# Routing weights: from SBUF rows by DMA, the first two by TensorE, and more unread products

**Profiler page.** One profiled execution on the slowest core, in us unless ns is written; L12 is line 12 of the kernel. 1 busy time (PEld: TensorE's weight loads), 2 busy tenths in 40 slices (PEclk: granted clock), 3 DMA queues, 4 the chain that ended last, 5 costly groups with the idle time before them and its releaser, 6 DMA issues. The chain is left out here.

```text
span 616.9 us, 7107 instructions; the slowest of 8 cores (593.8 to 616.9 us)
## 1 busy us (share of the span) xinstructions
PE 516.6 (84%) x2150; PEld 351.6 (57%) x2150; DVE 403.7 (65%) x975; ACT 296.8 (48%) x505; POOL 283.6 (46%) x259
## 2 busy tenths in 40 slices
PE   6899899999889899999829982897587987896686
PEld 4787678888545667776414330353265864544464
DVE  5436675466344556773289899999948866755454
ACT  3512466655330366764855783346426545223143
POOL 3131044455453254673359796969504552100125
PEclk9757768888667789999968996897788999788879
DMA  8570142232001042432024212312022310000041
GB/s 174 123 176 1 58 133 75 87 104 102 1 1 35 16 161 84 128 99 69 1 73 137 85 60 65 114 57 86 2 69 68 105 34 1 0 2 1 0 119 37
DMA packets 36890, 42.27 MB, mean 69 GB/s; under 512 B 14367, under 2 KB 21788, under 8 KB 36852
## 3 DMA queue, kind: packets, MB, share of 16 engines
q1 hardware_dynamic: 36852, 41.82, 23.6%
HBM read 41.10 MB, written 0.70 MB: 68 GB/s over the span
## 5 line engine op out<-in xcount | busy, mean ns | idle before, releaser
L935 POOL TENSOR_TENSOR mlp_hl<-mlp_h,mlp_hh 128x512 fp32r<-128x512 f32 x95 | 122.1, 1286 | 128.1 <-ACT mlp_hh L879 128.0
L879 ACT ACTIVATE mlp_hh<-mlp_h 128x512 fp32r<-128x512 f32 x95 | 59.9, 631 | 68.1 <-PE bank L953 48.2
L951 PE MATMUL bank<-mlp_xh,f_hi 128*128 128x512 f32 x182 | 82.1, 451 | 11.6 <-DVE mlp_h L812 6.3
L1850 POOL TENSOR_TENSOR ssm_dbu<-ssm_du,ssm_bs 128x512 f32<-128x512 f32 x64 | 80.6, 1287 | 14.4 <-DVE ssm_st L1788 8.6
L800 DVE SCALAR_TENSOR_TENSOR bank<-bank,bu_sb,mlp_sil 128x512 f32<-128x512 f32 x64 | 48.4, 757 | 54.5 <-ACT mlp_sil L891 32.4
L2060 PE MATMUL bank<-ssm_sc,ident 128*128 128x512 f32 x128 | 67.6, 659 | 13.5 <-POOL ssm_sc L1860 11.8
L952 PE MATMUL bank<-mlp_xl,f_hi 128*128 128x512 f32 x182 | 77.7, 427 | 0.0
L953 PE MATMUL bank<-mlp_xh,f_lo 128*128 128x512 f32 x182 | 77.3, 425 | 0.0
L1060 PE MATMUL bank<-minus_half,identb 128*128 128x256 bf16 x364 | 66.4, 335 | 3.2 <-POOLq L409 2.3
L812 DVE TENSOR_TENSOR mlp_h<-bank,mlp_wb 128x512 f32<-128x512 f32 x88 | 60.8, 691 | 11.0 <-issue 5.3
L1955 ACT ACTIVATE bank<-ssm_delta,ssm_negA 128x512 f32<-128x512 f32 x64 | 42.8, 686 | 41.4 <-DVE ssm_st L1788 36.0
(11 more groups left out here) (452 smaller groups left out, 907.3 us busy)
## 6 DMA issues: line engine op xcount, KB each, us to landing
mlp_wb<-mlp_rows SPq DMA_DIRECT2D x128, 128.0 KB, 2.9
ssm_bs<-ssm_rows SPq DMA_DIRECT2D x16, 512.0 KB, 3.6
mlp_wb<-mlp_rows SPq DMA_DIRECT2D x24, 256.0 KB, 3.4
ssm_cs<-ssm_rows SPq DMA_DIRECT2D x7, 256.0 KB, 4.3
st<-in_L_ffn_w SPq DMA_DIRECT2D x3, 512.0 KB, 5.2
st<-in_L_ffn_Wg SPq DMA_DIRECT2D x2, 512.0 KB, 7.3
st<-in_L_ffn_Wu SPq DMA_DIRECT2D x2, 512.0 KB, 9.1
st<-in_L_ffn_Wd SPq DMA_DIRECT2D x2, 512.0 KB, 6.3
```

The costliest lines, as they stand in the source:

```text
L879: nc.scalar.activation(D["hh"][:, b, :], D["h"][:, b, :], ACT.Copy).then_inc(m_hh, 1)
L935: nc.gpsimd.tensor_tensor(D["hl"][:, b, :], D["h"][:, b, :], D["hh"][:, b, :].bitcast(FP32), ALU.subtract).then_inc(m_hl, 1)
L951: nc.tensor.matmul(dst, weights(k, q, 0), hi, start=start, stop=False)
L1850: G.tensor_tensor(D["dbu"][:, u % DBU_RING, :], D["du"][c % 2][:, blk, :], D["bs"][:, g % 2, n % GROUP, :], ALU.mult).then_inc(s_dbu, 1)
```

**Timings so far.**

| what | value |
|---|---|
| time, median of 3 runs | 610.34 us (609.92 to 614.84) |
| the profiled execution | 618.61 us; slowest core's span 616.9 us |
| spans of the cores | 593.8 to 616.9 us |
| PE busy | 516.6 us, 84% |
| DVE, ACT, POOL busy | 403.7, 296.8, 283.6 us |
| unread products L1060 | x364, 66.4 us busy as PE |
| broadcasts of 128 KB, L698 | x128, median 2.9 us to landing |
| broadcasts of 256 KB, L701 | x24, median 3.4 us to landing |

**Reference program.**

```python
# kind 0 (L0_ffn), w_full [T, 32]: top-8 sigmoid affinities, normalised, zero elsewhere
gate = silu(jnp.einsum('th,ehi->eti', x, Wg) + bg[:, None, :])
up = jnp.einsum('th,ehi->eti', x, Wu) + bu[:, None, :]
down = jnp.einsum('eti,eih->eth', gate * up, Wd) + bd[:, None, :]
routed = jnp.einsum('te,eth->th', w_full, down)
```

**Change tried.** It does four things. The store to DRAM is dropped: broadcasts read the row of `wT` in SBUF. In kind 1, for the first group, the first two experts' weights are spread by TensorE (`cast`) and copied to `wb` by ScalarE. More `keep_busy` products are issued in all layers. Loads of ScalarE's Silu table are placed ahead of the last step of the opening instead of at the block's start.

```diff
@@ mlp_sync
                 e.wait_ge(m_wT, t + 1)
-                e.dma_start(mlp_rows[j % 2, 0:E, :], wT[j % 2][0:E, :]).then_inc(m_sent, 16)
-                e.wait_ge(m_sent, 16 * (t + 1))
                 if j == 0:
                     e.wait_ge(phase_done, 4 * phase)
-                for q in range(m.routed):
+                for q in range(m.casts if j == 0 else 0, m.routed):
...
-                            e.dma_start(wb[half * I0:(half + 1) * I0, b, :], row(mlp_rows[j % 2, 2 * q + half]).to_broadcast([I0, W])
+                            e.dma_start(wb[half * I0:(half + 1) * I0, b, :], wT[j % 2][2 * q + half:2 * q + half + 1, None, :].to_broadcast([1, I0, W])
...
-                        e.dma_start(wb[:, b, :], row(mlp_rows[j % 2, q]).to_broadcast([P, W])).then_inc(m_row[b], 16)
+                        e.dma_start(wb[:, b, :], wT[j % 2][q:q + 1, None, :].to_broadcast([1, P, W])).then_inc(m_row[b], 16)
@@ mlp_scalar
-            if m.kind == 0 or m.sups == 1:
-                nc.scalar.preload_act_table(ACT.Silu)
+            for q in range(m.casts):
+                e.wait_ge(m_cast, m.cast0 + q + 1)
+                nc.scalar.activation(D["wb"][:, q, :], CAST[q][:, :], ACT.Copy).then_inc(m_row[q], m.per_row)
@@ mlp_tensor
+            def cast(q):
+                for k in range(SUP):
+                    last = nc.tensor.matmul(CAST[q][:, k * P:(k + 1) * P], D["rest"][:, k, q:q + 1].to_broadcast([P, P]), ident[:, :],
+                                            start=True, stop=True)
+                last.then_inc(m_cast, 1)
...
                     e.wait_ge(m_w, t + 1)
+                    if m.kind == 1 and m.sups == 1:
+                        cast(0)
+                        cast(1)
...
+            if m.kind == 1 and m.sups > 1:
+                e.wait_ge(m_w, m.sup0 + 1)
+                cast(0)
@@ gate, after its product; back and wide, ahead of their waits, for the first group
+                if m.sups > 1 and j == 0 and q == 0:
+                    cast(1)
+                if j == 0 and q in (2, 3):
+                    if q == 2:
+                        e.wait_ge(m_row[0], m.row0 + m.per_row)
+                    keep_busy(banks[5], 8 if q == 2 else 4)
+                if j == 0 and 0 < q < 3:
+                    keep_busy(banks[5], 4)
@@ examples of the products added in the other layers
-            keep_busy(IDLE_IN[n], 6 if n == 1 else 3)
+            keep_busy(IDLE_IN[n], 7 if n == 1 else 5)
...
-                    keep_busy(idle, 12 if i else 20)
+                    keep_busy(idle, 15 if i else 30)
...
-            keep_busy(banks[3], 20)
+            keep_busy(banks[3], 30)
@@ end of the layers ahead of a routed layer, ScalarE
-            opening(2, 4, 7)
+            opening(2, 4)
+            nc.scalar.preload_act_table(ACT.Silu)
+            opening(7)
```

More of the change, by code:

```diff
@@ L524, in build @@
         m_wT = sem("m_wT")
+        m_cast = sem("m_cast")
         m_nb = sem("m_nb")
@@ L545, in result_bank @@
             return banks[5] if par else YB
+        CAST = banks[5:7]
         def first(j):
@@ L571, in __init__ @@
                 self.sup0 = NSUP * len(calls)
+                self.casts = 2 if kind else 0
+                self.cast0 = 2 * sum(c == 1 for c in calls)
                 self.exp0 = NSUP * sum(c == 1 for c in calls)
@@ L938, in mlp_pool, with keep_busy @@
             mlp_order(m, "gpsimd", prep, ((0, front),), nothing, (), nothing)
+        def keep_busy(bank, units):
+            for _ in range(units):
+                nc.tensor.matmul(bank[:, 0:2 * P], identb[:, :], minus_half[:, :].bitcast(BF16), start=True, stop=True)
         def mlp_tensor(e, m, ln0, opening=None):
@@ L1018, in back @@
                 b = m.buffer(par, q)
+                if q == 0 and m.kind == 1:
+                    e.wait_ge(m_row[0], m.row0 + m.per_row)
+                    e.wait_ge(m_row[1], m.row0 + m.per_row)
                 if q == 0 and not first(j):
@@ L1022, in back @@
                         e.wait_ge(r_power, len(POWER_BATCHES))
+                if j == 0 and q < 2:
+                    keep_busy(banks[5], 4)
                 e.wait_ge(m_hl, mm + (CREDIT + 1))
@@ L1056, in build @@
         SUMS = banks[1][:, 8:8 + 6 * ROUNDS].rearrange("p (n x) -> p n x", n=ROUNDS)
-        def keep_busy(bank, units):
-            for _ in range(units):
-                nc.tensor.matmul(bank[:, 0:2 * P], identb[:, :], minus_half[:, :].bitcast(BF16), start=True, stop=True)
         IDLE_IN = [banks[5], banks[5], banks[0], banks[0]] + [banks[2]] * (ROUNDS - 4)
@@ L1085, in power_sum @@
             if n > 1:
-                keep_busy(IDLE_IN[n], 3)
+                keep_busy(IDLE_IN[n], 4)
         def power_next(e, n):
@@ L1368, in lin_scalar @@
             power_roots(e)
+            S.preload_act_table(ACT.Silu)
             opening(7)
@@ L1456, in todo @@
                 if tau == LIN_DEPTH + 1:
+                    keep_busy(banks[2], 8)
                     rows_tensor(e)
@@ L1461, in todo @@
                     opening(1)
+                    keep_busy(banks[2], 4)
             unrolled(LIN_DEPTH, todo)
@@ L1468, in lin_tensor @@
             power_sum(e, 10)
-            keep_busy(banks[2], 12)
+            keep_busy(banks[2], 14)
             opening(7)
@@ L1573, in rnn_scalar @@
             rnn_turns((2, 1), stage, lambda tau: hi_scalar(e, 2, tau - 1) if 1 <= tau <= 3 else None)
-            opening(2, 3, 7)
+            opening(2, 3)
+            nc.scalar.preload_act_table(ACT.Silu)
+            opening(7)
         def rnn_tensor(e, ln0, opening):
@@ L1614, in rnn_tensor @@
                 last.then_inc(r_out, 1)
-            keep_busy(idle, 12)
+            keep_busy(idle, 22)
             opening(1)
-            keep_busy(banks[6], 3)
+            keep_busy(banks[6], 4)
             opening(3)
-            keep_busy(banks[6], 12)
+            keep_busy(banks[6], 16)
             opening(7)
@@ L2449, in mid @@
                 S.activation(D["oT"][:, b % 2, :], SB[0][:, 2 * P:4 * P], ACT.Copy).then_inc(g_oTused, 1)
+                if b == CIG - 1:
+                    S.preload_act_table(ACT.Sqrt)
             def squares(b):
@@ L2453, in squares @@
                 S.activation(D["sq"][:, b], D["hc"][:, b], ACT.Square).then_inc(g_sq, 1)
-                if b == CIG - 2:
-                    S.preload_act_table(ACT.Sqrt)
             ml_order(weights, mid, nothing, squares)
@@ L2467, in ml_tensor @@
             T.transpose(banks[7][:, 0:2], D["brows"][:, :], ident[0:2, 0:2]).then_inc(g_bias, 1)
-            keep_busy(banks[6], 20)
+            keep_busy(banks[6], 28)
             for i in range(NSUP):
@@ L2473, in ml_tensor @@
                 last.then_inc(xn_turned, 1)
-                keep_busy(banks[6], 5)
+                keep_busy(banks[6], 8)
             e.wait_ge(xT_ready, ln0 + NSUP)
@@ L2498, in ml_tensor @@
             e.wait_ge(g_rows, 2)
+            keep_busy(banks[1], 16)
             e.wait_ge(g_local, 3)
@@ L2504, in ml_tensor @@
             e.wait_ge(g_b0used, PRES)
-            keep_busy(banks[3], 8)
+            keep_busy(banks[3], 14)
             e.wait_ge(g_vkused, CHUNKS // 2)
@@ L2508, in ml_tensor @@
                 e.wait_ge(g_rows, 7 + turn)
+                if turn:
+                    keep_busy(banks[3], 3)
                 for c in range(c0, CGROUPS):
@@ L2555, in mid @@
                 u, k = CIG + b, b % 2
-                keep_busy(TB, 3)
+                keep_busy(TB, 5)
                 e.wait_ge(g_c, b + 1)
@@ L2575, in back @@
                 last.then_inc(g_o, 1)
-            keep_busy(banks[7], 14)
+            keep_busy(banks[7], 18)
             e.wait_ge(g_chain, 20)
@@ L2588, in ml_tensor @@
             last.then_inc(g_turn, 1)
-            keep_busy(banks[3], 4)
+            keep_busy(banks[3], 7)
             e.wait_ge(g_y, 2)
@@ L2594, in ml_tensor @@
             last.then_inc(g_down, 1)
-            keep_busy(banks[3], 20)
+            keep_busy(banks[3], 30)
             opening(1)
-            keep_busy(banks[3], 3)
+            keep_busy(banks[3], 5)
             opening(3)
-            keep_busy(banks[3], 16)
+            keep_busy(banks[3], 22)
             opening(7)
```

**Predicted.** TensorE was taken to bound the two wide expert blocks. Savings of 3 us (last block), 3.6 (wide blocks), 2 (first narrow block) and 1 (unread products) sum to 9.6: 601 us, range 590 to 612.

**Effect.** The edit cost 76.5% of the run time.

The changed kernel takes 1077.92 us (1076.06 to 1081.59, 4 runs) beside 610.13 us before: a ratio of 1.765, 95% interval 1.750 to 1.780. The profiled execution took 1076.24 us; its slowest core's span is 1074.5 us, and the cores lie between 1066.3 and 1074.5 us. They now hardly differ.

The account below looks back on a forecast made before the run.

Parts of the forecast that it names:

- without the trip I take 1.8 us, in each wide block: At each wide block's first pair: without the DRAM trip, 1.8 us saved of VectorE's 1.83 us idle; 3.6 in all.
- The rival: All copies of a row read one SBUF partition; 64 pairs at 3.74 us take 239 us, about 680 us total; chance 0.17.
- pairs no longer overlap: In the wide blocks, within the one-partition rival: each pair takes 3.74 us, 64 pairs 239 us where about 166 are used.
- Dropping the trip to DRAM: At the opening of the two wide blocks: VectorE's wait for the first pair shrinks by 1.8 us each, 3.6 together.
- The casts and table loads: Last block's first weights stand near 589, 3 us saved; first narrow block's table load moves ahead, weights come earlier, 2 us.
- The unread products: They fill gaps and may hold the clock, but some delay dependent chains: 1 us net gain; chance of slower 0.06.
- the sum's 9.6 us: Whole kernel: 3 (last block) + 3.6 (wide blocks) + 2 (first narrow block) + 1 (unread products), giving 601 us.

**Why the prediction was wrong.**

The prediction gave 601 us, in a range of 590 to 612; the changed kernel takes 1077.9 us instead of 610.1. The main cause is the source of the broadcasts: all 64 or 128 copies of a routing row now read one SBUF partition, and such reads together get 33 GB/s. In the two wide blocks (the routed layers that take 32 experts in pairs) that is 7.94 us for the 256 KB of a pair, while before the change a pair was used about every 2.6 us. With the rows back in DRAM and all else of the change kept, the kernel took 598.0 us beside 607.0 of before. With the SBUF rows alone, put into the kernel before, it took 1127.9 us. With the changed kernel's transfers read from 32 and 128 SBUF partitions instead of one, it took 588.7 us.

**The step that failed** is the one that let the broadcasts land as before. The prediction said of the first pair's wait in a wide block: "without the trip I take 1.8 us, in each wide block". It priced what left, the store to DRAM and its wait, and put the slower landing of the new transfer at nothing, on rows whose transfers had another kind of source. Measured, a 128 KB broadcast landed in 15.4 us instead of 2.9. That the waits moved into every pair, not only the first of each block, is what made it 458 us of span: 351 around the two wide blocks, 87 and 40 in the narrow ones (the routed layers of 8 experts), less some 20 gained elsewhere (13 of them ahead of the first wide block).

**The rival was named and mispriced.** The prediction did say, as its strongest way to a slower kernel, that all copies read one partition. It gave this a chance of 0.17 and made it about 680 us by letting pairs follow one another at 3.74 us, the time from issue to use of a wide block's first pair before the change. The kind of mechanism was right; the price was less than half of the real one, since that pair came from DRAM and said nothing of an SBUF partition's rate. The part that "pairs no longer overlap" was not what happened: with the limit relieved, pairs overlapped and came every 4.38 us. At 7.94 us a pair, 64 pairs are 508 us and not 239. The Trainium skill, SBUF — State Buffer, section "Door 1: The DMA port swizzle", gives one port 27 GB/s asymptotically and lets four neighbouring partitions share it. The runs agree with the mechanism. A pair's two rows, in neighbouring partitions, got 33.0 GB/s together. When one of the two was read 16 partitions away (another expert's row), which that section puts on a different port, they got 60 GB/s and the kernel took 846.2 us. The measured rate is a fifth above the page's figure. By that figure, as an estimate, a pair takes some 9.7 us and 64 pairs some 620 us in place of 166, which gives about 1055 us, far closer than 680. For want of a row of the trace it was given too small a chance; the absence of such a row was a reason to be unsure, not one for 0.17.

**Dropping the trip to DRAM: probably right in direction.** The forecast was 1.8 us in each of the two wide blocks, 3.6 in all. With an SBUF source spread over 32 and 128 partitions, which leaves the true weights out, the kernel took 588.7 us, where the same kernel with the rows in DRAM took 598.0. The ratios to before, 0.970 (0.956 to 0.984) and 0.984 (0.971 to 0.996), overlap a little, so the 9 us between them are not firm. As the median of the eight profiled cores, the layer with the first wide block took 101.1 us instead of 104.2 and the one with the second 108.9 in both. Part of the gain may come from the shorter landing of each transfer (2.3 against 3.4 us for 256 KB), which these runs do not separate.

**The casts and table loads: forecast 3 + 2 us, measured nothing.** The forecast was 3 us at the last block from spreading the first two experts' weights by TensorE, and 2 us in the first narrow block from that and from the table load placed earlier. With these parts alone the kernel took 610.0 us beside 609.5, a ratio of 0.998 (0.994 to 1.002). Eight small products were priced at 1.2 to 2.5 us from four transposes; they are 16 matmul instructions and took 2.05 us at the full clock and 3.79 us at the lower, and they stand in front of the block's first real products and of the store that the other experts' rows wait for. In the last block of the slowest core VectorE idled 6.5 us before its first multiplication instead of 7.8. As the median of the eight cores, the end came 32.1 us after the weights, and before the change 31.8. In the first narrow block the stretch from the last layer's addition to its own remained at 47 us.

**The unread products: forecast 1 us net, measured about 10.** These are matmuls whose result nobody reads. With the rows in DRAM, the kernel took 610.0 us with the products of before and 598.7 with those of the change: 1.6% less by the ratios to before, 0.998 and 0.982. The granted clock rose from 0.59 to 0.83 in the first layer and from 0.81 to 0.98 in the mLSTM layer, and these two layers became 5.0 and 2.9 us shorter, as the median of the eight cores. The forecast feared that the products would delay the chains between them; that cost was not seen. So the sum's 9.6 us was near what the change brings with its rows back in DRAM (9 and 11 us in two comparisons), but by terms that do not match: the agreement of that sum is chance.

**The clock in the changed kernel** is a consequence of the waits and not their cause: it was 0.63 in the wide blocks, where TensorE waits for VectorE and VectorE for the rows. With the source alone spread over many partitions the wide blocks had 1.00, and with the rows back in DRAM the routed blocks had 0.97 to 1.00.

**What to carry to other kernels.**

Before a transfer's source is moved, ask how many partitions its reads touch at one time, and multiply its bytes by the number of copies: a broadcast of one SBUF row to 64 partitions reads that row 64 times. If it lies in a loop, set this rate beside the pace of the loop, not only the latency beside the first wait. And a term that no row of the trace can price should widen the range or raise the rival's chance, above all where the loss would be far larger than the gain.

**What the runs showed of the hardware that was not expected.**

- Broadcasts that read a row from SBUF got 33.0 GB/s, whether a pair's two broadcasts read neighbouring partitions (wide blocks, 30 to 35 GB/s in 40 slices) or one broadcast reads one partition 128 times (narrow blocks, 28 to 33). When a pair's rows were 16 partitions apart it was 60 GB/s. At 33 GB/s the 16 DMA engines count as 87% occupied, where before they were at 38% with 119 GB/s: their busy share says that they hold transfers, not how many bytes they move.
- The same row in DRAM, read by 64 copies, did not show this limit: 128 KB landed in 2.9 to 3.0 us, and the second wide block moved 119 GB/s.
- From 32 partitions of SBUF, each read twice, 128 KB landed in 2.7 us, and 256 KB from 128 partitions in 2.3 us.
- About 250 more unread products (610 for 364) went with a higher granted clock and 1.6% less time, and no layer became longer by more than 0.4 us.
